# Second layer's expert lists: made four experts at a time inside the expert stage, from differences of running counts, instead of all at once in a stage ahead of it

**Trace summary.** The page is one execution under the profiler, slowest core; times in us unless marked ns, Lnnn a source line. Parts: engine busy times, 40 slices in busy tenths (PEclk is TensorE's granted clock), DMA queues, the critical chain, the costliest instruction groups (busy, mean ns, idle before and its releaser), DMA issues. The chain is left out here.

```text
span 1057.3 us, 15642 instructions
## 1 busy us (share of the span) xinstructions
PE 680.8 (64%) x4397; PEld 514.5 (49%) x4397; DVE 603.6 (57%) x2038; ACT 421.4 (40%) x951; POOL 529.7 (50%) x606
## 2 busy tenths in 40 slices
PE   3989999996213999999897028456654454444420
PEld 2456666665211898888897015334442343222310
DVE  1688777775787676666554665399987111111115
ACT  1767777772000655555464013233336332222200
POOL 3231565335301688888886460122210688888870
PEclk9999999998555999999999559787675555555555
DMA  5600333300001233333333600223310233333338
GB/s 146 214 1 2 93 92 94 93 11 11 21 0 18 33 43 42 43 44 44 44 42 37 159 1 1 61 65 88 92 55 1 55 51 52 53 50 52 52 34 238
DMA packets 102681, 61.47 MB, mean 58 GB/s; under 512 B 18976, under 2 KB 97872, under 8 KB 102608
## 3 DMA queue, kind: packets, MB, share of 16 engines
q0 software_dynamic: 24960, 20.24, 13.5%
q1 hardware_dynamic: 73488, 38.24, 13.4%
q10 hardware_dynamic: 4160, 2.10, 0.8%
HBM read 35.35 MB, written 25.20 MB: 57 GB/s over the span
## 5 line engine op out<-in xcount | busy, mean ns | idle before, releaser
L1356 POOL DMA_INDIRECT acc<-ysc,idx x72 | 115.9, 1610 | 31.2 <-issue 18.0
L1411 PE MATMUL ps<-w2s,hid_e 128*128 (+1 forms) x832 | 112.4, 278 | 0.4 <-ACT hid_e L1453 0.3
L1349 POOL DMA_INDIRECT gath<-hx,idx x72 | 73.5, 1021 | 77.2 <-DMA hx<-gateT 54.9
L2229 POOL DMA_INDIRECT acc<-ysc,idx x64 | 101.3, 1583 | 19.9 <-issue 19.2
L1411 PEld LDWEIGHTS ps<-w2s,hid_e 128*128 128x128 f32 x832 | 101.9, 193 | 3.5 <-issue 1.3
L2304 DVE TENSOR_SCALAR ysc<-ps,gath 128x128 f32<-128x128 f32 x64 | 18.0, 345 | 134.3 <-DMA acc<-ysc,idx 124.0
L665 DVE SCALAR_TENSOR_TENSOR qk<-ps,ex 128x1024 f32<-128x1024 f32 x64 | 78.2, 1222 | 25.3 <-ACT ex L582 25.2
L2221 POOL DMA_INDIRECT gath<-hx,idx x64 | 62.8, 982 | 57.3 <-SPq L2209 36.9
L870 PEld LDWEIGHTS ps<-qk 128*128 128x128 f32 x512 | 63.3, 194 | 54.3 <-issue 42.9
L580 ACT ACTIVATE ex<-ps 128x1024 f32<-128x1024 f32 x64 | 65.6, 1024 | 55.1 <-PE ps L861 54.6
L1393 PE MATMUL ps<-gT,w1t 128*128 128x128 f32 x576 | 82.4, 287 | 3.5 <-issue 1.8
(11 more groups left out here) (403 smaller groups left out, 1568.5 us busy)
## 6 DMA issues: line engine op xcount, KB each, us to landing
acc<-zt SPq DMA_DIRECT2D x4, 2112.0 KB, 9.9
accs<-acc SPq DMA_DIRECT2D x16, 512.0 KB, 7.2
hx<-rows SPq DMA_DIRECT2D x8, 384.0 KB, 2.7
gath<-hx,idx POOLq DMA_INDIRECT x136, 2.6
acc<-ysc,idx POOLq DMA_INDIRECT x136, 3.3
x_sb<-in_L_attn_x_dram ACTq DMA_DIRECT2D x4, 512.0 KB, 8.1
w1s<-in_L_ffn_W_dram SPq DMA_DIRECT2D x1, 2048.0 KB, 9.5
hx<-rows SPq DMA_DIRECT2D x8, 256.0 KB, 2.4
```

The source lines that it names most:

```text
L1349: eng.indirect_dma_start(out=gath[:, m % RING, :], out_offset=None, in_=hx0, in_offset=bass.IndirectOffsetOnAxis(ap=idx0[:, m:m + 1], axis ...
L1356: eng.indirect_dma_start(out=acc0[n % 2], out_offset=bass.IndirectOffsetOnAxis(ap=idx0[:, n:n + 1], axis=0), in_=ysc[:, n % 4, :], in_offs ...
L1411: last = eng.matmul(ps[:, 3 + q % 2, 0:D], hid[:, q % 2, k, :], w2, start=(k == 0), stop=(k == FK - 1))
L2229: eng.indirect_dma_start(out=acc[k % 2], out_offset=bass.IndirectOffsetOnAxis(ap=idx[:, e:e + 1], axis=0), in_=ysc[:, r % 2, k, :], in_off ...
```

**Timings so far.**

- median of 3 runs: 1058.99 us (1057.83 to 1059.1)
- profiled execution: 1059.09 us, its span 1057.3 us
- PE busy in the span: 680.8 us (64%)
- DVE busy: 603.6 us (57%)
- ACT busy: 421.4 us (40%)
- POOL busy: 529.7 us (50%)

**Task.**

```
flat_e = topk_idx.reshape(-1)                 # 4096 tokens x 8
order = jnp.argsort(flat_e); sorted_e = flat_e[order]
pos = jnp.arange(Sk) - offsets[sorted_e]      # place in the expert's queue
xe = jnp.zeros((E, CAP, H)).at[sorted_e, pos].set(x[order // K], mode='drop')   # E 64, CAP 128, H 128
h = silu(einsum('ech,efh->ecf', xe, w1)) * einsum('ech,efh->ecf', xe, w3)       # F 64
ye = einsum('ecf,ehf->ech', h, w2)
out = segment_sum(where(pos < CAP, ye[sorted_e, pos_c], 0) * flat_w, flat_t)    # per token
x = x + gb * (out + shared)
```

**Patch.** The list stage is gone as a stage of its own. In the routing stage GpSimd stores a second copy of the picks, `xe_prev`, moved by one tile, and one-time constants are other and smaller ones. In the expert stage TensorE first sums each expert's tiles (16 matmuls of one column) and multiplies the totals by a mask to get where each tile starts in an expert's queue. Then lists are made for one group of four experts at a time: two matmuls on `xe_sel` and `xe_prev` give the differences of running counts, ScalarE keeps them, VectorE makes a comparison `oh`, four matmuls of 32 rows each look up the counts, VectorE counts how many are at or below the slot number and writes 4 columns of `idx`. Four groups are listed ahead of the first round; after that round r lists group r + 4 between its other steps. TensorE now turns the rows of round r + 1 ahead of the second half of round r. GpSimd waits for each group's list before its gathers. The loops are written out.

```diff
-        keep = sb("keep", [P, E1, NT], BF16)
-        selR = sb("selR", [P, P + 1], BF16)
-        oneR = sb("oneR", [P, P + 1], BF16)
+        upto1 = sb("upto1", [P, P], BF16)
+        after1 = sb("after1", [P, P], BF16)
+        tiles_before = sb("tiles_before", [P, P], BF16)
         io_i = sb("io_i", [P, P], I32)
         iota = sb("iota", [P, P])
         cc_i = sb("cc_i", [P, 1], I32)
         ccol = sb("ccol", [P, 1])
-        pay = sb("pay", [P, EG, 2], BF16)
-        inM = sb("inM", [P, GROUPS, EG, P], BF16)
+        steps1 = sb("steps1", [P, 2, P + 1], BF16)
+        xe_sel = sb("xe_sel", [P, E1, NT], BF16)
+        xe_prev = sb("xe_prev", [P, E1, NT], BF16)
...
-                    eng.memset(keep[:, :, :], 1.0)
-                    eng.memset(oneR[:, :], 1.0)
-                    eng.memset(pay[:, :, :], 0.0)
-                    eng.memset(inM[:, :, :, :], 0.0)
                     eng.iota(io_i[:, :], pattern=[[1, P]], base=0, channel_multiplier=0)
                     eng.iota(cc_i[:, :], pattern=[[1, 1]], base=0, channel_multiplier=1)
-                    step(eng.memset(selR[:, :], -1.0))
-                    eng.memset(keep[:, :, 0:1], 0.0)
-                    step(eng.affine_select(out=selR[:, 0:P], in_=selR[:, 0:P], compare_op=ALU.is_gt, fill=0.0, base=0,
-                                           pattern=[[-1, P]], channel_multiplier=1))
+                    eng.memset(upto1[:, :], 1.0)
+                    eng.memset(after1[:, :], 1.0)
+                    eng.memset(xe_prev[:, :, 0:1], 0.0)
+                    step(eng.memset(steps1[:, :, P:P + 1], 1.0))
+                    eng.affine_select(out=upto1[:, :], in_=upto1[:, :], compare_op=ALU.is_ge, fill=0.0, base=0,
+                                      pattern=[[1, P]], channel_multiplier=-1)
+                    eng.affine_select(out=after1[:, :], in_=after1[:, :], compare_op=ALU.is_gt, fill=0.0, base=0,
+                                      pattern=[[-1, P]], channel_multiplier=1)
+                    eng.tensor_tensor(tiles_before[:, :], before[:, :], blockmask[:, :], ALU.mult)
+                    for a in range(EG):
+                        step(eng.memset(steps1[a * NT:a * NT + 1, :, P:P + 1], 0.0))
                     eng.tensor_copy(iota[:, :], io_i[:, :])
                     step(eng.tensor_copy(ccol[:, :], cc_i[:, :]))
-                    for a in range(EG):
-                        r = slice(a * NT, (a + 1) * NT)
-
-                        eng.tensor_scalar(pay[r, a, 0:1], ccol[r, :], float(-a * NT), None, ALU.add)
-                        last = eng.tensor_copy(pay[r, a, 1:2], ones[r, 0:1])
-                    step(last)
...
-                        eng.tensor_copy(xe_sel[:, :, i * 4:i * 4 + 4],
-                                        sel[:, u, :, :].rearrange("p k e -> p e k")).then_inc(sel_kept, 1)
+                        eng.tensor_copy(xe_sel[:, :, i * 4:i * 4 + 4], sel[:, u, :, :].rearrange("p k e -> p e k"))
+                        w = min(4, NT - 1 - i * 4)
+                        eng.tensor_copy(xe_prev[:, :, i * 4 + 1:i * 4 + 1 + w],
+                                        sel[:, u, 0:w, :].rearrange("p k e -> p e k")).then_inc(sel_kept, 1)
...
-                    for g in range(GROUPS):
-                        e = slice(g * EG, (g + 1) * EG)
-                        o = ps[:, g // 2, (g % 2) * 256:(g % 2) * 256 + P + 1]
-                        eng.matmul(o, xe_sel[:, e, :].rearrange("p e n -> p (e n)"), selR[:, :], start=True, stop=False)
-                        last = eng.matmul(o, rinc[:, e, :].rearrange("p e n -> p (e n)"), oneR[:, :], start=False, stop=True)
-                    last.then_inc(in_ps, 1)
-                    eng.wait_ge(oh_ready, 1)
-                    eng.wait_ge(in_act, 1)
-
-                    for g in range(GROUPS):
-                        if g >= 4:
-                            eng.wait_ge(slot_used[g % 2], (g - 4) // 2 + 1)
-                        eng.matmul(bank(g % 4), ohb[:, g, :], inM[:, g, :, :].rearrange("p e m -> p (e m)"),
-                                   start=True, stop=True)
-                        eng.matmul(ps[:, 4 + g % 4, 0:2 * EG], ohb[:, g, :], pay[:, :, :].rearrange("p e a -> p (e a)"),
-                                   start=True, stop=True).then_inc(slot_ps, 1)
...
-                    step(eng.tensor_scalar(f1[:, :], f1[:, :], spare[:, :], None, ALU.add))
-                    step(eng.tensor_scalar(nv[:, :, 1], nv[:, :, 1], spare[:, :], None, ALU.mult))
-                    step(eng.tensor_tensor(idx[:, :], f1[:, :], nv[:, :, 1], ALU.subtract))
-                    step.close()
...
-                            eng.wait_ge(ysc_ready, r + 2)
+                            eng.wait_ge(ysc_ready, r + 1)
                         for k in range(KE):
                             if r + 3 < RE:
+                                if k == 0:
+                                    eng.wait_ge(idx1_ready, r + 4)
...
+                    def taken(of, g):
+                        return of[:, g * KE:(g + 1) * KE, :].rearrange("p e n -> p (e n)")
+
+                    def steps_of(g):
+                        after(eng, steps_kept, g)
+                        eng.matmul(ps[:, 4, 0:P], taken(xe_sel, g), upto1[:, :], start=True, stop=False)
+                        eng.matmul(ps[:, 4, 0:P], taken(xe_prev, g), after1[:, :], start=False, stop=True).then_inc(steps_ps1, 1)
+
+                    def list_rows(g):
+                        eng.wait_ge(steps_kept, g + 1)
+                        eng.wait_ge(oh1_ready, g + 1)
+                        for a in range(KE):
+                            if a < 2:
+                                after(eng, looked1, 2 * (g - 1) + a + 1)
+                            else:
+                                eng.wait_ge(look1_ps, KE * g + a - 1)
+                            r = slice(NT * a, NT * (a + 1))
+                            eng.matmul(ps[:, 5 + a % 2, a // 2 * (P + 1):(a // 2 + 1) * (P + 1)], oh[r, g % 2, :],
+                                       steps1[r, g % 2, :], start=True, stop=True).then_inc(look1_ps, 1)
+
+                    def turn(r):
+                        eng.wait_ge(gathered[r % 4], (r // 4 + 1) * 16 * KE)
+                        after(eng, gT_ready, r)
+                        for k in range(KE):
+                            last = eng.transpose(bank(0)[:, k * P:(k + 1) * P], gath[:, r % 4, k, 0:D], ident[:, :])
+                        last.then_inc(g_ps, 1)
+
+                    def up(r):
+                        eng.wait_ge(gT_ready, r + 1)
+                        after(eng, hh_ready, r)
+                        for k in range(KE):
+                            last = eng.matmul(bank(1)[:, k * P:(k + 1) * P], gT[:, r % 2, k, :],
+                                              w13T[:, r * KE + k, :, :].rearrange("p a f -> p (a f)"),
+                                              start=True, stop=True)
+                        last.then_inc(up_ps, 1)
...
+                    for g in range(RE):
+                        last = eng.matmul(ps[:, 7, g:g + 1], taken(xe_sel, g), ones_bf[:, 0:1], start=True, stop=True)
+                    last.then_inc(tot1_ps, 1)
+                    steps_of(0)
+                    eng.wait_ge(tot1_ready, 1)
+                    eng.matmul(ps[:, 7, RE:2 * RE], tiles_before[:, :], totals[:, :], start=True,
+                               stop=True).then_inc(start_ps, 1)
+                    for g in range(LISTED):
+                        if g > 0:
+                            steps_of(g)
+                        list_rows(g)
+                    turn(0)
+                    for r in range(RE):
+                        up(r)
+                        if r + 1 < RE:
+                            turn(r + 1)
+                        if r + LISTED < RE:
+                            steps_of(r + LISTED)
+                        turn_hidden(r)
+                        if r + LISTED < RE:
+                            list_rows(r + LISTED)
+                        down(r)
...
+                    def keep_steps(g):
+                        eng.wait_ge(steps_ps1, g + 1)
+                        after(eng, look1_ps, KE * (g - 1))
+                        eng.activation(steps1[:, g % 2, 0:P], ps[:, 4, 0:P], ACT.Copy).then_inc(steps_kept, 1)
+
+                    def keep_rows(r):
+                        eng.wait_ge(g_ps, r + 1)
+                        after(eng, up_ps, r - 1)
+                        eng.activation(gT[:, r % 2, :, :].rearrange("p k c -> p (k c)"), bank(0),
+                                       ACT.Copy).then_inc(gT_ready, 1)
+
+                    eng.wait_ge(k_ready, 1)
+                    for g in range(LISTED):
+                        keep_steps(g)
+                    keep_rows(0)
+                    for r in range(RE):
+                        eng.wait_ge(up_ps, r + 1)
+                        after(eng, hh_ready, r - 1)
```

(205 more changed lines are left out.)

**Estimate beforehand.** GpSimd's gathers and scatters were taken to pace the expert stage, with 32.2 us of list making wholly on the path before them. 1059.0 - 24.2 + 4.5 + 1.2 = 1040.5 us, between 1034 and 1047.

**Effect.** Faster: a run takes 2.8% less time than it did.

The changed kernel takes 1027.79 us in the median (1027.03 to 1030.79) against 1058.51 us before (1057.83 to 1059.1): a ratio of 0.9715, 95% interval 0.9694 to 0.9737. The profiled execution took 1028.32 us, its span 1026.6 us.

What follows compares the result with a forecast made beforehand.

Steps and rivals of the forecast that it cites:

- GpSimd paces the expert stage, and the listing fits beside it: Expert stage: gather and scatter every 3.18 us, 12.7 us a round; later lists at about 4 us each keep that pace.
- The allowance of 1.2 us for slowed gathers: Expert stage: 1.2 us added to the forecast time for gathers slightly slowed by busier engines.
- Mis-sized terms of the expert stage: The forecast's sum for the expert stage: 24.2 us saved before the first gather, 4.5 and 1.2 us given back.
- Terms of the list path: Routing's end to first gather: totals, starts and comparison, lookups and VectorE's work; first gather near 799.6 us, 24.2 us earlier.
- The 16 totals: First group's list, before the first gather: summing 16 totals, put at 2.5 us.
- Starts and comparison: First group's list, before the first gather: starts and comparison, put at 2 us.
- the lookups: First group's list, before the first gather: four lookups, put at 0.7 us.
- VectorE's part: First group's list: four counts of 0.34 us with accumulator reads, two copies, three small operations; 3 us.
- A later list: Lists of later groups: about 4 us each, under the 5 us in which GpSimd issues four gathers.
- From landed rows to scaled ones in a later round: Steady rounds: turning 1.06 us, down 2.07 us and 4 us of listing make 8 to 9 us, within 12.7.
- What the first round gives back: First gather to first scaled result: about 21 us where it was 16.3, a loss of 4.5 us.
- a term for the stages ahead of the lists: Stages up to the end of routing: the forecast's sum has no term for any change there.

**Why the prediction had the direction right and the size wrong.**

The main cause of the gain is that GpSimd starts to gather after one list and not after sixteen: the first gather comes 5.42 us after routing where it came after 32.24, 26.8 of the 30.7 us. What counts is the place of the work and not its amount. With the same new listing, but all 16 lists ahead of the first gather, that wait was 46.1 us and the kernel took 1066.9 us in its one execution, where the kernel before took 1060.0 us on the same chip (1058.8 to 1065.4).

**GpSimd paces the expert stage, and the listing fits beside it: right.** Gather and scatter come every 3.18 to 3.19 us before and after. From first scatter to end the kernel takes 216.27 us, and 216.35 us with no list made in the rounds. The allowance of 1.2 us for slowed gathers was 0.4 us.

**What the forecast missed, in all.** It gave 1040.5 us and the kernel took 1027.8, so it was 12.7 us off. Mis-sized terms of the expert stage make 6.7 us of that, the stages ahead of the lists 4.9, variation ahead of those 0.6, and 0.5 is the time before, from which it started: 1059.0 us, which more executions put at 1058.5. The mis-sized terms alone would have put the time at 1033.8 us, just below the range of 1034 to 1047, and the stages ahead alone at 1035.6.

**Terms of the list path: right in kind, most of them too large.** The prediction had 8.0 us from routing to first gather (its four terms add up to 8.2), and it was 5.42. The 16 totals were put at 2.5 us and were there after 1.0; TensorE was busy only 0.57 us with them, with 0.51 us of weight loads beside. Starts and comparison were put at 2 us and took 1.1, the lookups at 0.7 and took 0.6, VectorE's part at 3 and took 1.8. The 0.9 us from the finished list to the gather had no term. A later list was put at 4 us and took 2.73: the small operations on 128x4 elements take 0.16 us each, and the next list's first two matmuls and ScalarE's copy run beside VectorE's counts. From landed rows to scaled ones in a later round 8 to 9 us were forecast, and 5.8 passed.

**What the first round gives back: mis-sized.** The prediction had the first round's down product wait for the second group's rows, and VectorE list a fifth group before it scales: both happened. It put the loss at 4.5 us (its 21 less 16.3 make 4.7), and it was 1.2. The second group's rows did land about when forecast (11.45 us after the first gather, for 11.9), but from there to the round's release passed 6.1 us and not 9: the down product (2.08 us) runs on TensorE while VectorE makes the fifth list (done at 807.41 us, the product at 807.65). With no list made in the rounds it was still 0.8 us of the 1.2. Together these terms were short by 6.7 us: 18.5 forecast, 25.2 measured (26.8 - 1.2 - 0.4). This is the larger part of the miss.

**The step that failed outright: a term for the stages ahead of the lists was left at nothing.** The sum took every stage up to the end of routing as it was, and gave no reason. The diff says otherwise: it drops a 7.0 us and a 1.8 us fill from the head of GpSimd's work in the second layer's mixer stage, and adds a cast to each chunk of routing. VectorE paid for GpSimd's work. In the mixer stage two neighbouring normalizations of VectorE, 0.34 us each in the median, were held together for 7.03 and 6.85 us, till just after the end of the 7.0 us fill of 8192 elements, and TensorE's first turning of normalized tiles waited until 10.55 us after VectorE began. Without the fills it started after 2.29 us, and the stage was 9.6 us shorter; with the two fills put back into tiles that nothing reads, it was 9.9 us longer again and the kernel took 1037.9 us, on a chip where the kernel before took 1060.0. In routing the added cast of 0.5 to 0.7 us falls on a 128x4 addition of VectorE, which went from 0.17 to 0.59 us in the median, in each of 8 chunks; with that cast moved to ScalarE the addition was back at 0.17 and the stage 4.9 us shorter, some of which may go with the granted clock (0.74 for 0.70 over the stage). The net of both stages is -4.9 us, and 0.6 us more lies ahead of them, where the kernels are the same and the traces of the changed kernel and its variants differ by up to 2.9 us (613.8 to 616.6).

The Trainium skill's page "SBUF — State Buffer", section "Who interferes with whom", has it that a VectorE `tensor_scalar`, when its operands allow the mode that uses two ports, and a GpSimd instruction exclude each other for the whole instruction, while a `tensor_reduce` on trn2 never does. The trace agrees: the held operations (7.03 and 6.85 us, 0.59 us) are `tensor_scalar` from SBUF to SBUF, and the sum over 256 elements just ahead of the addition took 0.42 us in both kernels, though it overlapped a cast. Which mode the held operations ran in no run shows. Read against the diff, the rule points to both missed terms with their sign.

**What to carry to other kernels.**

When a stage waits for a table of which only the first rows are needed at once, make it piecewise beside its consumer: here the piecewise listing costs 46 us as a whole where the old one cost 32, and still wins 26.8 us, since GpSimd, which takes the lists, needs 12.7 us a round and a list takes under 3. In a diff, look at every operation of GpSimd that comes or goes, in stretches where GpSimd is otherwise idle too, and ask what VectorE runs at that moment and who waits for it. Here the 7.0 us fill at the head of the stage held what TensorE's first turning waited for, and put it off by 8.3 us together with the 1.8 us fill. A 6.9 us fill that began after the first eight normalizations held one of VectorE's operations just as long, but TensorE waited only 0.64 us for it; what moving the first fill behind them would have given was not run.

**What the runs showed of the hardware that was not expected.**

- GpSimd's fill goes by elements and not by bytes: 128x8192 in bf16 took 7.00 us, 128x8192 in f32 took 6.92 us, and 128x2048 in bf16 took 1.80 us.
- An operation of 4 elements a partition on VectorE was held 0.42 us in the median by a GpSimd cast of 0.5 to 0.7 us: the size of VectorE's operation was no protection here.
- Sixteen matmuls of one column with 128x128 bf16 weights kept TensorE busy for 0.57 us in all, 0.51 us of weight loads beside them.
